# A two-layer transformer kernel: negated mean of the norms on GpSimd, attention's ramp, the recurrent layer's last masked level, and the place of a weight split

## The diff under test

- In every norm the negated mean is made by GpSimd, between the addition and the power, no longer by ScalarE.
- Attention issues 18 pieces of maxima ahead of the first scores instead of 16. Behind each piece come 1 or 2 idle matmuls instead of 1, and 4 more behind the last. Four loads of the third pair's operands are issued from the sync queue instead of ScalarE's.
- GpSimd splits the recurrent layer's 3 chunks of weights behind the scaling of pairs 1, 2 and 3 instead of all ahead of pair 0.
- In the recurrent layer the 4 units of level 6 (halves of 64 rows) get no masked copy; their product takes the left half's rows and writes the right half's.
- Five copies out of PSUM go from ScalarE to VectorE, with other banks for the transpositions; the diagonal weights (`gl`, `wd`) are made inside the loop of units; the gated sum stays in PSUM until it is multiplied.

```diff
@@ -128,7 +128,8 @@
     s_ve = c.sem("ln_ve", NT)
     s_rs = c.sem("ln_rs", NT)
     s_xn = c.sem("ln_xn", NT)
-    s_sh = c.sem("ln_shift", 2 * NT)
+    s_ng = c.sem("ln_negated", NT)
+    s_sh = c.sem("ln_shift", NT)
     s_tps = c.sem("ln_tps", NT)
     s_hi = c.sem("ln_hi", NT)
     s_lo = c.sem("ln_lo", NT)
@@ -160,6 +161,7 @@
         for i, t in enumerate(order):
             eng.wait_ge(*s_ag(i + 1))
             eng.tensor_tensor(rstd[:, t:t + 1], mv[:, t, 1:2], c.ln_consts[:, 0:1], ALU.add).then_inc(s_ve.sem, 1)
+            eng.tensor_tensor(shift[:, t, 0:1], mv[:, t, 0:1], c.ln_consts[:, 2:3], ALU.mult).then_inc(s_ng.sem, 1)
             eng.wait_ge(*s_ve(i + 1))
             eng.tensor_tensor(rstd[:, t:t + 1], rstd[:, t:t + 1], c.ln_consts[:, 1:2], ALU.pow).then_inc(s_rs.sem, 1)
 
@@ -172,13 +174,10 @@
         for i in range(NT + 1):
             if i < NT:
                 t = order[i]
-                eng.wait_ge(*s_ag(i + 1))
-                eng.activation(shift[:, t, 0:1], mv[:, t, 0:1], ACT.Copy, scale=-1.0).then_inc(s_sh.sem, 1)
-            if i < NT:
-                eng.wait_ge(*s_sh(2 * i + 1))
+                eng.wait_ge(*s_ng(i + 1))
                 eng.wait_ge(*s_rs(i + 1))
                 eng.activation(shift[:, t, 1:2], shift[:, t, 0:1], ACT.Identity, scale=rstd[:, t:t + 1]).then_inc(s_sh.sem, 1)
-                eng.wait_ge(*s_sh(2 * i + 2))
+                eng.wait_ge(*s_sh(i + 1))
                 eng.activation(XN[:, t, :], X[:, t, :], ACT.Identity, bias=shift[:, t, 1:2], scale=rstd[:, t:t + 1])\
                     .then_inc(s_xn.sem, 1)
             if i:
@@ -1091,7 +1090,7 @@
 NM, NS = len(M_PIECES), len(S_KEYS[0])
 M_STEPS = (3, 2, 3, 2, 2)
 M_LEAD = 9
-M_BEGIN = 16
+M_BEGIN = 18
 
 
 def query_span(k, y):
@@ -1298,6 +1297,9 @@
         for p in range(PAIRS):
             for s in range(2):
                 max_rows(p, s)
+                if p == 0 and s == 1:
+                    eng.wait_ge(*s_pd[0](16 * 6))
+                    stacks(eng, 2)
         for i in range(1, 4):
             store_w1(eng, i)
 
@@ -1427,7 +1429,8 @@
 
         for p, n in maxima_at(-1):
             maxima(p, n)
-            keep_awake(c, eng, 4, 1)
+            keep_awake(c, eng, 4, 2 if M_PIECES[n][2] == BANK else 1)
+        keep_awake(c, eng, 4, 4)
         for g in range(PAIRS * NS):
             p, i = divmod(g, NS)
             pieces = maxima_at(g)
@@ -1480,8 +1483,6 @@
 
         eng.wait_ge(*s_pd[0](16 * 6))
         stacks(eng, 1)
-        eng.wait_ge(*s_ms[1](16))
-        stacks(eng, 2)
         for g in range(PAIRS * NS):
             if g == 1:
                 eng.wait_ge(*s_pl(8))
@@ -1621,14 +1622,12 @@
         eng.wait_ge(*L["lo"](NT))
         eng.wait_ge(*s_m(1))
         eng.wait_ge(*stage_free)
-        eng.wait_ge(*s_st(1))
 
         def mix_in(h):
             eng.dma_start(stage[:, h % 2, 0:W2_CHUNK], A["mix_w"][:, h * W2_CHUNK:(h + 1) * W2_CHUNK]).then_inc(s_wi[h % 2].sem, 16)
 
-        mix_in(0)
-        mix_in(1)
-        for h in range(CHUNKS):
+        def mix_split(h):
+
             p = h % 2
             eng.wait_ge(*s_wi[p](16 * (h // 2 + 1)))
             if h >= 2:
@@ -1645,6 +1644,11 @@
             if p > 1 and p % 2 == 0:
                 eng.wait_ge(*s_cx(p // 2))
             scaled(eng, p)
+            if p == 0:
+                mix_in(0)
+                mix_in(1)
+            elif p <= CHUNKS:
+                mix_split(p - 1)
             if p % 2:
                 g = p // 2
                 eng.wait_ge(*s_cx(g + 1))
@@ -1688,6 +1692,7 @@
 DT_MAX = 100.0
 LEVELS = 7
 PAIRS_T = NT // 2
+WHOLE = 6
 MIX_W = (KD * XC, KD * INTER, KD * NH)
 CHANNELS = (4, 5, 0, 1, 2, 3)
 TABLES = [("end", LEVELS), ("all", 0)] + [(m, k) for k in range(LEVELS - 1, -1, -1) for m in ("base", "end")]
...
@@ -1815,6 +1822,16 @@
     s_o = c.sem("projected", NT)
     s_xd = c.sem("x_rows", NT)
 
+    TURN_BANK = (6, 6, 2, 4, 6)
+    ON_DVE = ((2, 0), (2, 1), (4, 1))
+
+    def turned_copy(eng, copy, i, q):
+
+        eng.wait_ge(*s_tp(2 * i + q + 1))
+        src = c.bank(TURN_BANK[i] + q).rearrange("p (t n) -> p t n", t=4)
+        dst = bt[:, 4 * q:4 * q + 4, :] if i == 0 else xt[:, 4 * q:4 * q + 4, (i - 1) * P:i * P]
+        copy(dst, src).then_inc((s_td if (i, q) in ON_DVE else s_tc).sem, 1)
+
     BX_AT = {-1: (0,), 0: (1,), 1: (2,), 5: (3,), 7: (4,), 12: (5,), 14: (6,)}
 
     def after_unit(i):
@@ -1882,14 +1899,15 @@
 
         def turned(i, src):
 
+            if i in (2, 3):
+                eng.wait_ge(*s_cv(i + 3))
             for q in range(2):
-                g = 2 * i + q
-                if g >= 2:
-                    eng.wait_ge(*s_tc(g - 1))
-                else:
-                    eng.wait_ge(*s_te(TABLES_FIRST - 1 + g))
+                if i == 0:
+                    eng.wait_ge(*s_te(TABLES_FIRST - 1 + q))
+                elif i in (1, 4):
+                    eng.wait_ge(*s_tc((1 if i == 1 else 3) + q))
                 for b in range(4):
-                    ins = eng.transpose(c.bank(6 + q)[:, b * P:(b + 1) * P], src[:, (4 * q + b) * P:(4 * q + b + 1) * P], c.ident[:, :])
+                    ins = eng.transpose(c.bank(TURN_BANK[i] + q)[:, b * P:(b + 1) * P], src[:, (4 * q + b) * P:(4 * q + b + 1) * P], c.ident[:, :])
                 ins.then_inc(s_tp.sem, 1)
 
         eng.wait_ge(*s_si(1))
@@ -1909,24 +1927,33 @@
             if t:
                 eng.wait_ge(*s_s(t + 1))
             else:
-                eng.wait_ge(*s_tc(2))
-                eng.wait_ge(*s_cv(5))
+                eng.wait_ge(*s_tc(7))
+                eng.wait_ge(*s_td(3))
             eng.matmul(c.bank(4), bt[:, t, :], x7[:, t % 2, :], start=True, stop=True).then_inc(s_bx.sem, 1)
 
         def cs(t):
             eng.wait_ge(*s_s(t + 1))
             if t >= 4:
-                eng.wait_ge(*s_ya(t - 3))
+                eng.wait_ge(*s_y(t - 3))
             eng.matmul(acc(t), cc[:, t * P:(t + 1) * P], S[:, t % 2, :], start=True, stop=True).then_inc(s_cs.sem, 1)
 
         def unit(i):
             p, k = UNITS[i]
-            eng.wait_ge(*s_gm(i + 1))
+            if MASKED[i]:
+                eng.wait_ge(*s_gm(sum(MASKED[:i + 1])))
             eng.wait_ge(*s_xa(i + 1))
             eng.wait_ge(*s_xb(i + 1))
             eng.wait_ge(*s_u(i + 1))
             for j in range(2):
-                ins = eng.matmul(acc(2 * p + j), gm[:, i % RING, j, :], xw[:, i % RING, j, :], start=False, stop=True, skip_group_check=True)
+                t = 2 * p + j
+                if MASKED[i]:
+                    ins = eng.matmul(acc(t), gm[:, i % RING, j, :], xw[:, i % RING, j, :], start=False, stop=True, skip_group_check=True)
+                    continue
+                half = 1 << k
+                for b in range(0, P, 2 * half):
+                    left, right = slice(b, b + half), slice(b + half, b + 2 * half)
+                    ins = eng.matmul(acc(t)[right, :], G[left, t, right], xw[left, i % RING, j, :], start=False, stop=True,
+                                     skip_group_check=True)
             ins.then_inc(s_pu.sem, 1)
 
         def gate(t):
@@ -1979,7 +2006,8 @@
         if j == 0:
             eng.wait_ge(*s_a(1))
         if TABLES_FIRST <= j < TABLES_FIRST + 2:
-            eng.wait_ge(*s_tc(10))
+            eng.wait_ge(*s_tc(7))
+            eng.wait_ge(*s_td(3))
         elif j >= 2:
             eng.wait_ge(*s_te(j - 1))
         eng.matmul(c.bank(6 + j % 2), masks[:, j, :], a[:, :, :].rearrange("p t h -> p (t h)"), start=True, stop=True)\
@@ -2011,10 +2039,8 @@
 
         def turned(i):
             for q in range(2):
-                eng.wait_ge(*s_tp(2 * i + q + 1))
-                src = c.bank(6 + q).rearrange("p (t n) -> p t n", t=4)
-                dst = bt[:, 4 * q:4 * q + 4, :] if i == 0 else xt[:, 4 * q:4 * q + 4, (i - 1) * P:i * P]
-                eng.activation(dst, src, ACT.Copy).then_inc(s_tc.sem, 1)
+                if (i, q) not in ON_DVE:
+                    turned_copy(eng, lambda dst, src: eng.activation(dst, src, ACT.Copy), i, q)
 
         eng.wait_ge(*s_dn(1))
         eng.activation(e, e, ACT.Exp).then_inc(s_de.sem, 1)
@@ -2035,17 +2061,10 @@
         tap(5)
         silu(1)
         turned(0)
-        silu(2)
-        silu(3)
-        turned(1)
-        eng.wait_ge(*s_gp(1))
-        for q in range(2):
-            eng.activation(G[:, 4 * q:4 * q + 4, :], c.bank(q).rearrange("p (t s) -> p t s", s=P), ACT.Copy).then_inc(s_ge.sem, 1)
-        silu(4)
-        turned(2)
-        silu(5)
-        turned(3)
-        turned(4)
+        for i in range(2, NX):
+            silu(i)
+        for i in (1, 3, 4):
+            turned(i)
         for j in range(TABLES_FIRST, len(TABLES)):
             decay(j)
 
@@ -2105,14 +2124,18 @@
             convolve(i)
         eng.memset(ss[:, 2, :], -0.5)
         eng.memset(ss[:, 3, :], EPS)
-        eng.wait_ge(*s_gd(1))
```

(55 more changed lines are left out.)

## The computation

```python
x = x + 0.5 * moe_top1(layernorm(x))     # 2 experts, 1024 wide
x = x + attention(layernorm(x))          # causal, 16 heads of 16
x = x + 0.5 * moe_top1(layernorm(x))
x = x + 0.5 * moe_top2(layernorm(x))     # 8 experts, 1024 wide
x = x + recurrent(layernorm(x))          # below
x = x + 0.5 * moe_top2(layernorm(x))
```

```python
gate, xBC, dt = split(hidden @ in_proj_w.T)        # 512, 512+2*128, 64 heads
x, B, C = split(silu(causal_conv4(xBC)))
dt = clip(softplus(dt + dt_bias), 0, 100); Adt = -exp(A_log) * dt
y[l] = sum over s <= l of (C[l] . B[s]) * exp(sum of Adt over s+1..l) * dt[s] * x[s]  (per head)
y = (y + D * x) * silu(gate)
return rms_norm(y) * norm_w @ out_proj_w.T
```

## The kernel as it stood

| | before |
|---|---|
| median of 3 runs | 963.73 us (962.53 to 965.37) |
| profiled execution's own time | 959.09 us |
| its span | 957.3 us |
| busy TensorE / VectorE / ScalarE / GpSimd | 86% / 63% / 45% / 37% |
| mean granted clock of TensorE | 0.954 |
| DVE L2144 in 640 to 785 us, 28 of them | 34.3 us busy |
| DVE L2109 (reduction for the diagonal weights) | 1.22 us |
| POOL L2207 (product ahead of it) | 2.36 us |
| ACT L2017 (copies out of the transpositions), 10 in 640 to 775 us | 618 ns each |
| POOL L2233 (diagonal terms) | 15.8 us idle before them, ended by DVE L2152 |

### One profiled run, no edit

One profiled execution on the slowest core, in us unless ns is written; L12 is line 12 of the kernel. 1 busy time (PEld: TensorE's weight loads), 2 busy tenths in 40 slices (PEclk: granted clock), 3 DMA queues, 4 the chain that ended last, 5 costly groups with the idle time before them and its releaser, 6 DMA issues.

```text
span 957.3 us, 20813 instructions
## 1 busy us (share of the span) xinstructions
PE 824.6 (86%) x7572; PEld 539.0 (56%) x7573; DVE 604.7 (63%) x1079; ACT 429.2 (45%) x995; POOL 355.4 (37%) x419
## 2 busy tenths in 40 slices
PE   3399979689987799998899999897899867999994
PEld 2166644233333346664789998444344434999993
DVE  5656656689953446646555664786798646556655
ACT  6445543257773434435344543475111162445441
POOL 2312134141110302123445542326997533455530
PEclk9999999799998799988999999899999998999997
DMA  8335645231124324422986661200000014666644
GB/s 291 118 96 170 179 156 182 71 100 33 28 101 171 103 64 160 150 63 69 334 301 236 227 236 61 88 0 1 0 1 0 1 44 167 234 236 228 236 153 149
DMA packets 45909, 125.35 MB, mean 131 GB/s; under 512 B 10201, under 2 KB 23466, under 8 KB 39822
## 3 DMA queue, kind: packets, MB, share of 16 engines
q0 software_dynamic: 13872, 69.54, 20.7%
q1 hardware_dynamic: 25834, 47.78, 15.2%
q10 hardware_dynamic: 6132, 7.05, 2.3%
HBM read 97.28 MB, written 26.71 MB: 130 GB/s over the span
## 4 chain that ended last, share of the span: by engine, by line
PE 59%; DVE 13%; POOL 8%; ACT 7%; DMA 6%; issue 6%; ACTq 0%; SPq 0%; POOLq 0%; DVEq 0%
PE psum L602 17%; PE psum L572 12%; PE psum L558 9%; PE psum L1411 4%; POOL mem L2222 3%; DMA mem<-xn_dram,mem 2%; DVE mem L1549 2%; POOL mem L2218 2%; PE psum L1383 2%; PE psum L545 2%; PE psum L114 1%; PE psum L1357 1%; PE psum L583 1%; ACT mem L182 1%; POOL ln_rstd L164 1%
## 5 line engine op out<-in xcount | busy, mean ns | idle before, releaser
L602 PE MATMUL psum<-mem 128*128 x1536 | 178.9, 273 | 3.7 <-DVE mem L847 2.5
L602 PEld LDWEIGHTS psum<-mem 128*128 128x128 f16 x1536 | 146.0, 98 | 24.1 <-issue 4.7
L959 POOL DMA_INDIRECT y_dram<-mem x64 | 66.0, 1032 | 187.1 <-DVE mem L863 187.1
L572 PE MATMUL psum<-mem 128*128 128x128 f16 x2208 | 130.8, 220 | 0.0
L695 ACT ACTIVATE mem<-psum,mem 128x128 f32<-128x128 f32 x368 | 104.9, 368 | 56.3 <-PE psum L572 54.9
L572 PEld LDWEIGHTS psum<-mem 128*128 128x128 f16 x2208 | 126.7, 98 | 0.8
L954 POOL DMA_INDIRECT mem<-xn_dram,mem x64 | 65.3, 1021 | 103.4 <-PE psum L545 78.7
L558 PE MATMUL psum<-mem 128*128 x432 | 102.4, 397 | 0.4 <-issue 0.3
L1549 DVE TENSOR_REDUCE mem<-psum 128x2 f32<-128x1024 f32 (+2 forms) x96 | 87.6, 945 | 15.2 <-PE psum L1357 9.9
L1497 ACT ACTIVATE mem<-psum 128x512 f32<-128x512 f32 (+1 forms) x160 | 79.9, 552 | 37.5 <-PE psum L1391 21.4
L854 DVE CAST mem<-mem 128x512 f16<-128x512 f32 x92 | 45.7, 496 | 79.2 <-ACT mem L695 78.1
(11 more groups left out here) (257 smaller groups left out, 1328.6 us busy)
## 6 DMA issues: line engine op xcount, KB each, us to landing
stage<-in_w SPq DMA_DIRECT2D x32, 512.0 KB, 3.9
w_rows<-mem SPq DMA_DIRECT2D x8, 1024.0 KB, 8.8
xn_dram<-mem ACTq DMA_DIRECT2D x32, 128.0 KB, 1.7
mem<-y_dram SPq DMA_DIRECT2D x16, 256.0 KB, 4.9
mem<-in_w_gate SPq DMA_DIRECT2D x4, 512.0 KB, 7.2
mem<-in_w_up SPq DMA_DIRECT2D x4, 512.0 KB, 10.4
mem<-in_w_down SPq DMA_DIRECT2D x4, 512.0 KB, 13.7
mem<-y_dram SPq DMA_DIRECT2D x16, 128.0 KB, 2.8
```

Of the source, the lines that this page charges most:

```text
L572: ins = eng.matmul(c.bank(2 * p + j // half)[:, j % half * P:(j % half + 1) * P], mats[q][:, l, k, j * P:(j + 1) * P], x[:, p, k, :], star ...
L602: ins = eng.matmul(c.bank(6)[:, 0:D], a[:, 0 if gated else p, q * half + j, :], w[:, at], start=(i == 0), stop=(i == 3 * CF - 1))
L959: eng.indirect_dma_start(c.y_dram[:, :], bass.IndirectOffsetOnAxis(ap=yidx[:, b:b + 1], axis=0), yo[:, b % 2, :], None).then_inc(s_ys[b % ...
```

## Expected

It took VectorE's maxima and their memory round trip to pace attention's start, and GpSimd the recurrent layer's chain. Terms -2 - 3 + 2 - 3.5 - 2 - 1.5 gave -10 us, 9 kept: 955 us, 8 in 10 between 949.5 and 961.

## On the chip

The kernel needs nearly the same time, 0.41% less.

The kernel with the change took 959.06 us in the median of 20 runs (954.73 to 961.55), beside 962.66 us for the kernel before in 20 runs: ratio 0.9959, 95% interval 0.9943 to 0.9975, or 3.9 us less. The forecast was 955 us, with 949.5 to 961 as its range.

The account below looks back on a forecast made before the run.

Parts of the forecast that it names:

- the loop's 3 us: Recurrent layer's loop: -3 us from four mask products, +2 us from diagonal products moved in, -2 us from the gated product.
- the tail: Recurrent layer behind its loop: the gated product with one operand in PSUM saves VectorE time, -1.5 us.
- Attention's start: Before the first scores: two more maxima use VectorE's idle time, extra idle matmuls may hold the clock, -2 us.
- off the path: Attention: splitting the mixer weights between pairs does not touch the path that sets the time, 0 us.
- The layer's beginning: Recurrent layer before its loop: diagonal weights and a reduction leave, VectorE no longer waits for five copies, -3.5 us.
- The loop of units: Recurrent layer: chain mostly on GpSimd; masks -3 us, diagonal products +2 us, gated product -2 us.
- GpSimd's 30% of the chain of waits: Recurrent layer, 640 to 785 us: GpSimd's right-hand scaling and mask product take 30% of the chain of waits.
- The gated product with an operand in PSUM: Recurrent layer: 1436 ns from memory, 675 ns for a comparable operation; 6 us of VectorE, partly hidden; GpSimd also slowed.
- The norms: Six norms: ScalarE loses 0.20 us per tile, the negation delays GpSimd's power by somewhat less, 0 us.
- The way to slower that was named: Negation +0.2 us at half of 48 tiles, idle matmuls delay first scores, diagonal weights outweigh masks: 967 us; slower 0.06.

Follow-up runs that it names:

- the first trace: The profiled execution of the kernel before, nothing changed; that kernel took 962.66 us in the median of 20 runs.

## Looking back

### Why the prediction was right or wrong

The kernel went from 962.66 to 959.06 us (ratio 0.9959, 0.9943 to 0.9975). The main cause is two gains, of which the larger is in the recurrent layer, ahead of its loop and behind it: with only the recurrent layer's changes made the kernel took 0.9946 of before (0.9917 to 0.9975) and the layer 152.5 us for 155.6 in the trace. The other is in attention: with only its changes made the kernel took 0.9971 of before (0.9950 to 0.9991), and attention 142.0 us for 143.9, as the mean of seven traces and of three. From both goes a 1.3 us delay in the first norm. By the traces that is 3.1 + 1.9 - 1.3 = 3.7 us, and 3.9 us were measured. That they agree so well is partly chance: by the times of the parts alone the sum is 7.4 us, and the intervals are too wide to tell. The forecast was 9 us less, 955 us. The direction and the range of 949.5 to 961 us held, the size did not: the loop's 3 us were missing, the tail gave half, and a delay stood nowhere in the sum.

- Attention's start, forecast at -2 us from two row maxima more before the first scores and from more idle matmuls: held. With attention's changes alone it was 2.8 us. TensorE's granted clock from 163 to 203 us rose from 0.83 (mean of 0.82 and 0.84) to 1.00 with the whole change, and over whole runs the mean clock was 0.947 before, 0.956 with attention's changes alone and 0.949 with the recurrent layer's alone. How much is the clock's and how much the two earlier maxima's was not taken apart.
- The weights' chunks split between the pairs of heads, forecast at 0: held in sum, for another reason than "off the path". Their loads lengthen a store of 8 KB of maxima, which stands in the chain, from 3.7 to 6.7 us. With the chunks put back ahead of the first pair the store took 3.5 us again, but the third pair's load stood in the chain with 10.4 us instead of 6.2, and attention was as long (141.8 us).
- The layer's beginning, forecast at -3.5 us because the diagonal weights and five copies no longer hold up VectorE's first product for the state: the right mechanism, and nearly the size. From the layer's first product to its loop it is 2.9 us less at the same granted clock: 45.3 to 42.4 us with 0.76 to 0.79 in the last 7 to 8 us of it, 43.5 to 40.6 with 1.00 there. The two changes were not tried one by one. Up to the first product for the state it is 3.0 to 3.8 us less (38.2 to 35.2 us at a clock of 0.96 and 0.95, to 34.4 at 1.00). From there to the loop, with the clock at 0.76 to 0.79, 0.9 us is given back (8.0 us for 7.1); the product for the state itself takes 1.55 us, beside a product of GpSimd, for 0.69.
- The loop of units, forecast at -3 us for masks, +2 for the diagonal products, -2 for the gated product: this is the step that failed. All of it happened on the engines (with the recurrent layer's changes alone GpSimd was busy for 75.0 us instead of 83.1, VectorE for 78.8 instead of 82.9), and the loop stayed: 97.2 us for 97.0, and 98.9 with the whole change, at a granted clock of 0.95. The prediction took GpSimd's 30% of the chain of waits to mean that its microseconds are the loop's. With all 28 masked copies left out instead of none, both at a clock of 1.00, GpSimd was busy for 21.8 us less and the loop was 2.1 us shorter (93.8 for 95.9 us). No engine alone sets it. TensorE is busy for 87 of 98 us, VectorE for 79 and GpSimd for 75, and the waits of the loop end in turn on each other's scaling, product or copy: taking work from one of them leaves the others' work and their waits. As far as single traces show it, TensorE counts most of the three, though not fully: when the clock cost it 3.2 us (0.95 for 0.98 in the same code) the loop grew by 1.7, and with half the gate's products left out it was busy for 3.3 us less and the loop 1.2 us shorter. Two traces at the same clock differ by 1.2 us themselves.
- The gated product with an operand in PSUM, 675 ns forecast by a comparable operation: 692 ns. That the old form also slowed GpSimd is not borne out: GpSimd's product beside it took 1.07 us before and after.
- The tail, from the loop to the layer's last rows, forecast at -1.5 us: 12.9 us for 13.7 at the same clock of 1.00, so 0.8 us. The 15.1 us of the first trace had a clock of 0.89. The direction was right and the size half.
- The norms, with the negated mean made by GpSimd, forecast at 0: alone 1.0006 (0.9988 to 1.0025), so no more than noise in the time. But a step was overlooked. ScalarE's negation was also its first activation, and the table load that goes with it was hidden at 0.72 us; taken away, the load of 1.28 us starts behind GpSimd's first power, at 7.3 us, and the first sub-layer begins at 40.1 us for 38.6. With one spent activation ahead of the first wait the load is at 0.73 us again and the sub-layer begins at 38.8 us. In the Trainium skill, "ScalarE: Activation LUTs", section "What ACT_TABLE_LOAD costs", the load is measured at about 1283 ns for every set; the trace agrees (1283 ns each).
- The way to slower that was named, with the negation in every norm's chain at +0.2 us for half of 48 tiles, did not come: beyond the table load, the norms' part shows 0.2 us at the first sub-layer.

Still open: the whole change with the spent activation added, for the early table load, took 0.9921 of before (0.9898 to 0.9944), 3.7 us below the whole change, of which 1.3 us are shown, and with the four masked copies put back it took 0.9921 too, for which its trace shows no more than a higher clock in the loop (1.00 for 0.95). The recurrent layer varies by 4.5 us among traces of nearly the same code (149.6 to 154.1 us). The clock goes with most of that: the shortest has 5.4 us at a clock of 1.00 ahead of the loop where the others have 7.9 or 8.0 at 0.78 or 0.79, the longest a loop of 98.9 us at 0.95. Why the clock differs between runs of the same code no run here shows.

### What to carry to other kernels

Before an engine's microseconds are counted as the stage's, add up the busy time of the others in the same stretch: where three engines are busy for 75 to 90% and wait for each other in turn, take work from all or shorten the chain between them. Before a stretch is compared between two traces, compare TensorE's granted clock in it: here two traces of the same code differ by 1.8 us in a stretch of 5 to 7 us, with a clock of 1.00 and of 0.76. When an instruction is moved off ScalarE, ask whether it was the one that brought the table in early. And where a transfer moves to another time, look at which small transfer in the chain it now meets.

### What the runs showed of the hardware

- A product of TensorE over 64 rows into 64 (f32, 512 columns) takes as long as one over 128 into 128: 625 and 617 ns in the mean, 589 and 592 ns in the median.
- A multiplication of 128x512 f32 on VectorE with both operands in SBUF took 1436 ns in the mean: 1.47 to 1.60 us in the seven that ran beside a GpSimd product of 128x512, and 693 ns in the one beside which GpSimd had only 128x1. With one operand in PSUM all eight took 692 or 693 ns, seven of them beside such a GpSimd product. In the Trainium skill, "GPSIMD Engine Reference", section "8. Key points", GpSimd shares its SBUF interfaces with VectorE and contends with its instructions that have two SBUF inputs; these durations agree.
- A store of 8 KB took 6.4 to 6.7 us when loads of two 448 KB chunks had been issued 0.8 us ahead of it, and 3.5 and 3.7 us for the same store in the two kernels in which the last of those loads was issued 14 us ahead or more.
- The same 10 products of TensorE ahead of the loop kept it busy for 4.5 us at a granted clock of 1.00 and for 6.2 us at 0.76 to 0.79.
